# Four buffers instead of two for the transposed rows of a shared FFN stage, and that stage written out on TensorE

**Profile.** How to read it: one execution, slowest core, us unless ns; L and a number is a source line. 1 busy time by engine, 2 the same in 40 slices (tenths; PEclk the granted TensorE clock), 3 DMA queues, 4 the chain that set the end, 5 groups by cost and what they waited for, 6 DMA issues and landing times.

```text
span 624.4 us, 17931 instructions
## 1 busy us (share of the span) xinstructions
PE 514.5 (82%) x4818; PEld 398.3 (64%) x4819; DVE 497.3 (80%) x1507; ACT 397.1 (64%) x938; POOL 347.8 (56%) x370
## 2 busy tenths in 40 slices
PE   1877887798788897646879999999999999498783
PEld 1555665556555655413768888888888887355553
DVE  2488887777777777768458999999999999468897
ACT  2776666666666664549356677666766774567671
POOL 5223777777777777777006766666666687400000
PEclk9999889978998989968899999999999999989998
DMA  8474555545554453534222332332233221269722
GB/s 259 153 214 148 172 177 179 170 166 171 172 170 167 166 185 120 170 96 132 71 52 84 90 85 86 84 92 83 81 91 91 80 80 54 70 217 301 241 80 68
DMA packets 86225, 83.82 MB, mean 134 GB/s; under 512 B 8412, under 2 KB 66418, under 8 KB 86194
## 3 DMA queue, kind: packets, MB, share of 16 engines
q1 hardware_dynamic: 77266, 65.78, 34.5%
q0 software_dynamic: 8928, 17.67, 8.3%
HBM read 52.73 MB, written 27.41 MB: 128 GB/s over the span
## 4 chain that ended last, share of the span: by engine, by line
PE 39%; POOL 17%; DVE 15%; issue 12%; ACT 7%; DMA 6%; SPq 1%; ACTq 1%; POOLq 0%; DVEq 0%
POOL expert_rows L439 13%; PE ps L1265 8%; PE ps L1249 5%; PE ps L1102 4%; PE ps L1251 4%; PE ps L1250 4%; PE ps L1268 4%; DVE x_all L980 3%; POOL rs L423 3%; DMA xcb<-xn_t 2%; PE ps L1070 2%; PE ps L1238 2%; ACT h_hi L541 2%; DVE work L644 2%; DMA adj_sb<-in_adj_dram 2%
## 5 line engine op out<-in xcount | busy, mean ns | idle before, releaser
L458 POOL DMA_INDIRECT expert_out<-y_sb,dest x142 | 148.9, 1049 | 93.5 <-issue 59.0
L439 POOL DMA_INDIRECT expert_rows<-xr,idx x128 | 136.9, 1070 | 59.1 <-issue 35.8
L605 ACT ACTIVATE adj_sb<-ps,b 128x256 f32<-128x256 f32 x284 | 111.5, 475 | 66.2 <-PE ps L1251 54.3
L1265 PE MATMUL ps<-w,h_hi 128*128 x568 | 97.4, 273 | 2.2 <-DVE h_lo L1002 1.4
L1002 DVE TENSOR_TENSOR h_lo<-adj_sb,h_hi 128x1024 f16<-128x1024 f32 x71 | 87.6, 1234 | 2.4
L1249 PE MATMUL ps<-xb,w 128*128 128x256 f16 x284 | 77.7, 274 | 4.0 <-ACT xb L614 1.0
L1268 PE MATMUL ps<-w,h_lo 128*128 x568 | 78.1, 219 | 0.0
L1250 PE MATMUL ps<-xb,w 128*128 128x256 f16 x284 | 77.4, 273 | 0.0
L1251 PE MATMUL ps<-xb,w 128*128 128x256 f16 x284 | 77.4, 273 | 0.0
L540 ACT ACTIVATE adj_sb<-ps,b 128x512 f32<-128x512 f32 x64 | 45.4, 709 | 34.3 <-PE ps L1197 30.3
L1129 PE MATMUL ps<-work 128*128 128x128 f32 x512 | 64.7, 287 | 1.6 <-issue 1.3
(11 more groups left out here) (165 smaller groups left out, 1209.5 us busy)
## 6 DMA issues: line engine op xcount, KB each, us to landing
adj_sb<-in_adj_dram SPq DMA_DIRECT2D x16, 1024.0 KB, 5.7
rows_sb<-expert_rows SPq DMA_DIRECT2D x71, 130.0 KB
work<-in_x_dram SPq DMA_DIRECT2D x32, 256.0 KB, 3.1
work<-expert_out SPq DMA_DIRECT2D x16, 512.0 KB, 4.8
x_all<-work SPq DMA_DIRECT2D x16, 256.0 KB, 3.9
xn_t<-xc SPq DMA_DIRECT2D x16, 256.0 KB, 6.0
xcb<-xn_t SPq DMA_DIRECT2D x16, 256.0 KB, 4.0
out_dram<-x_all SPq DMA_DIRECT2D x16, 256.0 KB, 2.2
```

The source lines that it names most:

```text
L439: pool.indirect_dma_start(rows, bass.IndirectOffsetOnAxis(ap=idx[:, p, j:j + 1], axis=0), xr[:, p, j % T].bitcast(I32), None).then_inc(sca ...
L458: pool.indirect_dma_start(ytok, bass.IndirectOffsetOnAxis(ap=dest[:, 2 * k + h:2 * k + h + 1], axis=0), y_sb[:, k % SAVES, h], None, bound ...
L605: last = act.activation(h_sb[:, q, c, 0:BLK], ps[:, 2 * q + c // 2, (c % 2) * BLK:(c % 2 + 1) * BLK], ACT.Gelu, bias=b1[:, bass.ds(e * FC ...
L1265: pe.matmul(ps[:, 4 + q, 2 * s * D:2 * (s + 1) * D], h_hi[:, q, c, s * P:(s + 1) * P], w, start=(c == 0 and s == 0), stop=False)
```

**Old kernel.**

| what | before |
|---|---|
| time, median of 3 runs | 626.15 us (624.53 to 626.33) |
| the profiled execution's own time | 626.19 us |
| its span in the trace | 624.4 us |
| PE busy | 514.5 us (82%) |
| DVE busy | 497.3 us (80%) |
| ACT busy | 397.1 us (64%) |
| POOL busy | 347.8 us (56%) |
| granted PE clock, mean | 0.941 |

**Task.**

```python
def ffn(x, Wr, W1s, b1s, W2s, b2s, W1p, b1p, W2p, b2p):   # x: (16, 512, 128), F = 512, 8 experts
    shared = gelu(x @ W1s + b1s) @ W2s + b2s
    rw = softmax(x @ Wr)
    topw, topi = top_k(rw, 2)
    topw = topw / sum(topw)
    mask = sum(one_hot(topi, 8) * topw[..., None], axis=-2)
    h = gelu(einsum('bsd,edf->bsef', x, W1p) + b1p)
    priv = einsum('bsef,efd->bsed', h, W2p) + b2p
    return shared + einsum('bsed,bse->bsd', priv, mask)

x = x + gnn(layernorm(x), adj, W_t, b_t, W_h, theta)
return x + ffn(layernorm(x), Wr, W1s, b1s, W2s, b2s, W1p, b1p, W2p, b2p)
```

**Patch.**

`xcb`, which holds the transposed rows in SBUF, has four buffers instead of two, each with a semaphore of its own. A batch's load waits for the up product four batches back rather than two. Ahead of the routed experts SP loads batches 4 to 7 rather than 4 and 5. In the last stage SP issues each turn's load, now that of four batches ahead, before the turn's gathers instead of after them. PE's loop over pairs of batches in that stage becomes straight code.

```diff
@@ -29,6 +29,7 @@
 EARLY = 4
 META = 4
 SAVES = 4
+XCB = 4
 BIG = 1.0e30
 LN_EPS, DEG_EPS = 1e-5, 1e-6
 
@@ -164,7 +165,7 @@
         xb = sb("xb", [P, 2, 2, BLK], F16)
         y_sb = sb("y_sb", [P, SAVES, 2, D])
         y_half = sb("y_half", [P, 2, 2, D])
-        xcb = sb("xcb", [P, 2, 2, S], F16)
+        xcb = sb("xcb", [P, XCB, 2, S], F16)
         yg = work[:, 0:RING * 2 * T * D].rearrange("p (r t k d) -> p r t k d", r=RING, k=2, d=D)
 
 
@@ -187,7 +188,7 @@
         dest_made = sem("dest_made")
         up_done, h_done, split_hi, split_done, down_done, y_part, y_done = (
             sem("up_done"), sem("h_done"), sem("split_hi"), sem("split_done"), sem("down_done"), sem("y_part"), sem("y_done"))
-        xcb_in, out_saved, gathered = sem2("xcb_in"), sem("out_saved"), [sem(f"gathered{r}") for r in range(RING)]
+        xcb_in, out_saved, gathered = [sem(f"xcb_in{r}") for r in range(XCB)], sem("out_saved"), [sem(f"gathered{r}") for r in range(RING)]
         sh_up, sh_h, sh_split, sh_down, sh_comb, sh_add = (
             sem("sh_up"), sem("sh_h"), sem("sh_split"), sem("sh_down"), sem("sh_comb"), sem("sh_add"))
 
@@ -296,9 +297,9 @@
 
             def xc_in(b):
                 sp.wait_ge(xc_saved[b % 2], 16 * (b // 2 + 1))
-                if b >= 2:
-                    sp.wait_ge(sh_up, FC * (b - 1))
-                sp.dma_start(xcb[:, b % 2].rearrange("p h s -> p (h s)"), xc_dram[b * P:(b + 1) * P, :]).then_inc(xcb_in[b % 2], 16)
+                if b >= XCB:
+                    sp.wait_ge(sh_up, FC * (b - XCB + 1))
+                sp.dma_start(xcb[:, b % XCB].rearrange("p h s -> p (h s)"), xc_dram[b * P:(b + 1) * P, :]).then_inc(xcb_in[b % XCB], 16)
 
             def weights_load(n):
                 e, q = cut_order(n), n % 2
@@ -338,7 +339,7 @@
 
             for k in range(2):
                 block_in(k, k, True)
-            for b in range(4, EARLY + 2):
+            for b in range(4, EARLY + XCB):
                 xc_in(b)
             with sp.Fori(1, NK // 2) as half:
                 for q in range(2):
@@ -361,11 +362,11 @@
             for r in range(SAVES):
                 sp.wait_ge(y_saved[r], 16 * 2 * ((NK + SAVES - 1 - r) // SAVES))
             for i in range(NB - EARLY):
+                if EARLY + i + XCB < NB:
+                    xc_in(EARLY + i + XCB)
                 for b in (2 * i, 2 * i + 1):
                     if b < NB:
                         y_in(b)
-                if EARLY + i + 2 < NB:
-                    xc_in(EARLY + i + 2)
                 for b in final_in(i - 1):
                     out_to(b)
             for b in final_in(NB - EARLY - 1):
@@ -1182,12 +1183,13 @@
 
                     if known(b) and b == NB + 1:
                         pe.wait_ge(w_low, 1)
-                        shared_up(0, 0, 0, 0, True)
+                        shared_up(0, True)
                     if known(b) and b == NB + 2:
-                        shared_up(1, 1, 1, 0, False)
-
-            def shared_up(b, q, x, turn, first):
-                pe.wait_ge(xcb_in[x], 16 * (turn + 1))
+                        shared_up(1, False)
+
+            def shared_up(b, first):
+                x = b % XCB
+                pe.wait_ge(xcb_in[x], 16 * (b // XCB + 1))
                 for c in range(FC):
                     if not first:
                         pe.wait_ge(sh_h, FC * (b - 1) + c + 1)
@@ -1218,7 +1220,7 @@
             for b in range(EARLY):
                 shared_down(b, b % 2, b < 2)
                 if b + 2 < EARLY:
-                    shared_up(b + 2, b % 2, b % 2, b // 2 + 1, False)
+                    shared_up(b + 2, False)
 
 
             pe.wait_ge(tables, TABLES)
@@ -1294,19 +1296,16 @@
                 if k == NK - 1:
 
                     pe.wait_ge(h_done, 2 * NK)
-                    shared_up(EARLY, side(EARLY), 0, EARLY // 2, True)
+                    shared_up(EARLY, True)
                 down(expert(k), k, k % 2, False)
 
 
-            shared_up(EARLY + 1, side(EARLY + 1), 1, EARLY // 2, False)
+            shared_up(EARLY + 1, False)
             pe.wait_ge(y_done, NK)
-            with pe.Fori(EARLY // 2, NB // 2 - 1) as half:
-                shared_down(2 * half, side(EARLY), False)
-                shared_up(2 * half + 2, side(EARLY), 0, half + 1, False)
-                shared_down(2 * half + 1, side(EARLY + 1), False)
-                shared_up(2 * half + 3, side(EARLY + 1), 1, half + 1, False)
-            shared_down(NB - 2, side(EARLY), False)
-            shared_down(NB - 1, side(EARLY + 1), False)
+            for b in range(EARLY, NB):
+                shared_down(b, side(b), False)
+                if b + 2 < NB:
+                    shared_up(b + 2, False)
 
 
 # ---- launch: one core; inputs and outputs as the reference has them ----
```

**Outcome.** New time over old: 0.9847, so faster.

| | before | after |
|---|---|---|
| time, median | 625.96 us (624.53 to 626.33, 4 runs) | 616.69 us (613.18 to 617.87, 4 runs) |
| the profiled execution's own time | 626.19 us | 617.72 us |
| its span in the trace | 624.4 us | 615.9 us |
| granted PE clock, mean | 0.941 | 0.944 |

The ratio is 0.9847, with a 95% interval of 0.9801 to 0.9892: the change takes about 9 us off. Beside the experiments the kernel before was run 14 times more: 624.69 us (622.88 to 628.71).

A forecast was written before the change was run, and what follows sets the result against it. The prediction took DVE to end the last stage's line, held up by GELUs behind late loads of transposed rows. From 626.15 us it took 11.4 off and added 1.2 and 2, giving 618 us, within 615 to 622.

The forecast's parts named there:

- The first term: In the last stage, DVE's waits for GELUs from batch 6 on: at most 11.4 us to be won.
- The 2 us: In the last stage, an allowance of 2 us for waits that reappear, ACT and PE having little slack.
- The price of the first gathers: At the last stage's start, batch 8's load ahead of the first gathers delays DVE's first addition by about 1.2 us.
- The straight code on PE: In PE's last stage, straight code replaces only a loop of five passes and should cost nothing.
- The reason: In the last stage, four buffers let loads be issued earlier, so PE's 10.0 us of waiting for transposed rows should vanish.

The follow-up runs named there:

- run 14: Not a label, but part of "run 14 times more": the kernel before, unchanged, timed again beside the experiments; 624.69 us (622.88 to 628.71).

**Why the prediction was right, and what it had wrong.**

The main cause of the 8 to 9 us: the loads of transposed rows in the last stage reached PE too late, because of where they stood in SP's in-order queue. The load of batch 6 stood behind SP's wait for the last scatters of the routed experts and behind the first 1 MB of gathers; from batch 8 on the loads stood behind output stores that waited for DVE's additions, and all but the last two behind 1 MB of gathers (only the first 8 of the 12 turns have gathers). PE stood still for 10.0 us for these rows (6.87 of them for batch 6), and DVE's subtractions waited 11.39 us for the GELUs behind PE, from batch 6 on (6.12 of them at batch 6). After the change PE waits for no load, and DVE's waits for those GELUs are 1.69 us.

- **The size of the gain.** The prediction took 11.4 us of DVE waits as the most that could be won, and put 2 us back for waits that would reappear. The waits were 11.39 us, and 1.69 us are left. The first term was right because it counted the waits of DVE, the engine that ends the work of each batch. The 2 us were worked out from no row, so that they came so near was luck.
- **The price of the first gathers.** The prediction charged 1.2 us for the first addition coming later, behind the load of batch 8. In the trace it begins 1.34 us later, but 0.93 us of that was there before the stage began; seen from the subtraction of batch 5, it is 0.41 us. That is only a rough size: in three profiled kernels with the gathers first this addition began 5.00, 5.12 and 5.56 us after that subtraction, in the two with one load first 5.73 and 5.97, so that the price lies between 0.2 and 1.0 us. The term was set too high, by an amount that the runs do not settle. The 1.3 us between 618 and the measured 616.69 are less than the spread of the changed kernel's own four runs (613.18 to 617.87) and are not worth sharing out.
- **The straight code on PE.** It was held to cost nothing. Written out alone, with two buffers and SP's old order, the kernel took 624.87 us, a ratio of 1.0005 (0.998 to 1.003).
- **The reason.** Here the prediction was wrong in part. It put the gain down to the four buffers, and saw in the new place ahead of the gathers only a price. It also had every load issued behind output stores, which holds for the later ones, but not for that of batch 6, the longest wait. In fact either one, the four buffers or the new place, does most of the work. With two buffers and only the load moved ahead of the gathers the kernel took 618.17 us, and the stretch from the subtraction of batch 5 to that of batch 15 shrank by 7.51 of the 9.36 us: the load was issued sooner and landed in 2.9 us instead of 4.8, and that was enough for every batch but batch 6. With four buffers and the load behind the gathers as before, the kernel took 616.29 us and the stretch was 0.33 us shorter still. The two are two remedies for one lateness, and their gains do not add up.
- **What the buffers added beyond the order.** It lies at the start of the stage. With two buffers and the load first, the rows of batch 6 still began to load only when the stage began, and DVE waited 1.94 us there. With four buffers, but the rows of batches 6 and 7 loaded only at the stage's start, the stretch was 2.86 us longer than in the changed kernel, and DVE lost that time waiting for gathers that stood behind these loads. So having the two batches in SBUF ahead of time is worth 2 to 3 us, as it leaves the queue free for the gathers just when they are wanted.

Even that may not have needed four buffers. In the kernel before, PE's last up product of batch 4, which frees the buffer for batch 6, ran at 531.01 us (start, us, instruction), and the load into it was issued at 542.80:

```profile
531.01 0.38 PE L1197 MATMUL ps<-xcb,w 128*128 128x512 f16 x1
...
547.64 0.61 PE L1195 MATMUL ps<-xcb,w 128*128 128x512 f16 x1 [6.87 <-DMA xcb<-xn_t]
```

What SP waited for in between is among its own waits in the kernel before, 541 to 610 us (total us, times, longest; a wait that ends in the window counts whole):

```profile
SPq L358 <- DVE x_all L980: 42.2, 12, 6.6
SPq L362 <- DMA expert_out<-y_sb,dest: 27.1, 1, 27.1
SPq L300 <- PE ps L1197: 2.6, 1, 2.6
```

The first of these rows in the kernel after, in the same window:

```profile
SPq L359 <- DVE x_all L981: 45.8, 14, 5.3
```

L362 is the wait for the routed experts' last scatters, L358 (L359 after) the wait for DVE's additions ahead of an output store, L300 the wait for a free `xcb` buffer. SP waited for a free buffer once, for 2.6 us, so it was the place in the program and hardly a lack of free buffers that held the loads up. The load of batch 6 does not need those scatters; with two buffers it could have stood ahead of the wait for them, some 11 us sooner. No run tried that. The 42.2 us by themselves prove little, as SP waits for the additions just as long after the change (45.8 us), when nothing waits for a load any more. Neither remedy takes that wait away: four buffers let the loads be two turns further ahead of it, and the place ahead of the gathers wins back about 3 us behind it (1.1 us of issue and 1.9 us of landing), which is more than PE was short of at batches 9 and 12 (3.2 us in two waits).

PE's long wait for batch 6 had a second cost, which the prediction did not count. PE's granted clock fell while it stood, and was 0.50 of full speed from 545 to 551 us, the lower of its two levels (1.2 and 2.4 GHz). Its first products for batch 6 took 0.61 to 0.63 us instead of 0.38, and ACT's first GELU began 1.63 us behind the first of them; with the load alone moved ahead of the gathers, where these products ran at full clock, it was 0.99 us. So about 0.6 of the 6.12 us of batch 6 are, by estimate, the slower clock.

Two statements of the Trainium skill bear on this. "DMA: Bandwidth & Descriptors", section "Queues, rings and completion order", says that each DMA engine consumes the descriptors of a ring in order. The landing times agree: 4.8 us with 1 MB of gathers just ahead in the queue, 2.9 us without. "Trainium Kernel Development and Optimization", section "Best Practices", advises double-buffering to overlap DMA with compute. Here DVE waited 11.39 us behind late loads with two buffers, and 3.68 us were left with the same two buffers and another order of issue: the number of buffers says how early a load may be issued, and the order of the queue says when it is.

What holds the last stage after the change is not tested by a run. From the subtraction of batch 6 on, DVE's waits for GELUs and loads add up to 1.69 us in the trace, which speaks for DVE's own work setting the pace from there, but does not show it.

**What to carry to other kernels.**

When an engine waits for a load, look at what the issuing queue itself waited for just ahead of that load before adding buffers. Where it was not a free buffer but data that the load does not need, another place in the order may do as much: here it gave 7.51 of 9.36 us, and four buffers without it gave all. Two remedies for the same wait don't add up, so each should be timed alone. At the start of a stage, loads that could have been made earlier also delay the others in the queue, and that may cost more than their own lateness.

**What the runs showed that I had not expected.**

With two loads more (512 KB) at the head of the queue, the stage took 2.9 us longer, and not through the engine that needed them: PE's 3.7 us of waiting for them were hidden, while the first gathers, and with them DVE's first addition, came 2.9 us later. And a load of 256 KB that took 4.8 us to land took 2.9 us when it was issued 1.1 us earlier, ahead of the gathers, while these landed in 4.8 us (median) in both kernels in the same turns. Moving the small load ahead of the large ones was thus free in the later turns, where the gathers have time in hand: in none of the six profiles did an addition after the first wait for them. In the first turn it was not quite free, as the first addition waits for them.
